# A Mamba2 and FP4 feed-forward layer on eight cores: halo columns copied by ScalarE, and another place for the first weight pieces of the third projection tile

**Trace summary.** One profiled execution on the slowest core, in us unless ns is written; L12 is line 12 of the kernel. 1 busy time (PEld: TensorE's weight loads), 2 busy tenths in 40 slices (PEclk: granted clock), 3 DMA queues, 4 the chain that ended last, 5 costly groups with the idle time before them and its releaser, 6 DMA issues.

```text
span 4155.0 us, 75414 instructions; the slowest of 8 cores (4132.7 to 4155.0 us)
## 1 busy us (share of the span) xinstructions
PE 3817.7 (92%) x21768; PEld 1923.8 (46%) x21768; DVE 2836.9 (68%) x5749; ACT 1481.5 (36%) x2547; POOL 1047.2 (25%) x1630
## 2 busy tenths in 40 slices
PE   0188999999999979999999799999999999999998
PEld 0033444444444456566666344444444444444443
DVE  2325887887877667677775567667667676676675
ACT  3365656666666545455554011111111111111110
POOL 0034555555455521112121111111111111111110
PEclk9999999999999989999999899999999999999999
DMA  9556555655555498866677733333333333333331
GB/s 192 153 170 212 175 162 160 180 161 163 178 157 154 140 168 173 192 167 156 158 160 165 148 86 93 96 82 92 90 83 97 93 87 97 86 94 96 86 83 50
DMA packets 722654, 554.07 MB, mean 133 GB/s; under 512 B 613584, under 2 KB 623104, under 8 KB 715984
## 3 DMA queue, kind: packets, MB, share of 16 engines
q1 hardware_dynamic: 656016, 342.70, 36.5%
q0 software_dynamic: 66240, 206.56, 14.7%
HBM read 227.67 MB, written 176.95 MB: 97 GB/s over the span
## 4 chain that ended last, share of the span: by engine, by line
PE 85%; SPq 4%; DMA 3%; issue 2%; DVE 1%; POOL 1%; ACT 1%; ACTq 0%; DVEq 0%; POOLq 0%
PE pm L815 19%; PE p_d L1607 15%; PE p_u L1593 14%; PE p_g L1585 14%; PE po L1347 10%; PE pc L827 5%; DMA wbuf<-out_proj_w 1%; PE pg L1340 1%; PE p_y L1304 1%; PE p_y L1306 1%; PE pseg L1288 1%; PE p_y L1310 1%; PE pst L1327 1%; SPq L1526 1%; SPq L1066 1%
## 5 line engine op out<-in xcount | busy, mean ns | idle before, releaser
L815 PE MATMUL pm<-xhT,wnt 128*128 128x512 bf16 x4224 | 959.9, 381 | 0.0
L1621 ACT ACTIVATE gs<-p_g 128x512 f32<-128x512 f32 (+1 forms) x384 | 215.7, 562 | 1627.0 <-PE p_g L1585 1595.9
L1593 PE MATMUL p_u<-wu,xq 128*128 128x512 bf16 (+1 forms) x3072 | 672.7, 362 | 13.3 <-DVE hb L1631 13.3
L1585 PE MATMUL p_g<-wg,xq 128*128 128x512 bf16 (+1 forms) x3072 | 671.1, 361 | 0.0
L815 PEld LDWEIGHTS pm<-xhT,wnt 128*128 128x128 bf16 x4224 | 414.8, 98 | 505.9 <-issue 12.8
L1607 PE MATMUL p_d<-wd,hqT 128*128 128x512 bf16 x2816 | 622.7, 381 | 21.5 <-DMA hqT<-hq 21.5
L1347 PE MATMUL po<-wot,g 128*128 128x512 bf16 x2048 | 475.1, 380 | 0.0
L1507 POOL TENSOR_TENSOR ptb<-ptb,ub 128x1024 f32<-128x1024 f32 x64 | 149.6, 2338 | 1211.0 <-DVE ptb L1656 1194.5
L1593 PEld LDWEIGHTS p_u<-wu,xq 128*128 128x128 bf16 x3072 | 300.7, 98 | 322.6 <-issue 15.9
L1585 PEld LDWEIGHTS p_g<-wg,xq 128*128 128x128 bf16 x3072 | 300.6, 98 | 308.3 <-issue 0.5
L1607 PEld LDWEIGHTS p_d<-wd,hqT 128*128 128x128 bf16 x2816 | 276.4, 98 | 357.6 <-issue 28.9
(11 more groups left out here) (145 smaller groups left out, 5050.8 us busy)
## 6 DMA issues: line engine op xcount, KB each, us to landing
s_xc<-xst POOLq DMA_DIRECT2D x272, 128.0 KB, 2.4
ubuf<-u SPq DMA_DIRECT2D x16, 2048.0 KB, 9.6
s_siluz<-zst POOLq DMA_DIRECT2D x256, 128.0 KB, 2.7
zl<-s_siluz SPq DMA_DIRECT2D x32, 1024.0 KB, 7.7
s_part<-pstg POOLq DMA_DIRECT2D x64, 512.0 KB, 6.2
ptb<-s_part POOLq DMA_DIRECT2D x64, 512.0 KB, 4.3
ub<-u POOLq DMA_DIRECT2D x64, 512.0 KB, 5.2
out<-ptb POOLq DMA_DIRECT2D x64, 512.0 KB, 3.0
```

The costliest lines, as they stand in the source:

```text
L815: i = tensor.matmul(pm[n % 4][:], wnt[:, k * F + f0: k * F + f0 + 128], xhT[t % 2][:, k * TILE:(k + 1) * TILE], start=(k == 0), stop=(k == ...
L1585: i = tensor.matmul(p_g[g % 2][:, 0:i1 - i0], x[:, k * TILE + xo: k * TILE + xo + 128], wgt_v[c][:, k, :], start=(k == 0), stop=(k == KD - 1))
L1593: i = tensor.matmul(p_u[g % 2][:, 0:i1 - i0], x[:, k * TILE + xo: k * TILE + xo + 128], wut_v[c][:, k, :], start=(k == 0), stop=(k == KD - 1))
L1621: scalar.activation(gs[g % 3][:, 0:i1 - i0], p_g[g % 2][:, 0:i1 - i0], AF.Silu).then_inc(gs_ok)
```

**Old kernel.**

- time, median of 2 runs: 4223.71 us (4158.68 to 4288.73)
- profiled execution: 4156.66 us, span 4155.0 us
- spans of the 8 cores: 4132.7 to 4155.0 us, granted clock 0.980 to 0.982
- TensorE busy, whole span: 3817.7 us (92%)
- VectorE, ScalarE, GpSimd busy: 68%, 36%, 25%
- 600 to 700 us: TensorE, VectorE, ScalarE, GpSimd busy: 100.00, 88.76, 61.40, 51.78 us
- chain that ended last: TensorE's share: 85%
- convolution (L827) waited for ScalarE's `preb` (L615), 200 to 1900 us: 55.7 us, 6 times, longest 21.5
- convolution waited for GpSimd's zeroing of the halo (L897): 22.2 us, 3 times, longest 7.7
- convolution waited for GpSimd's halo copy (L900): 1.5 us, once
- 16 projection matmuls, four of the convolution, at full clock: 3.62 us, 1.03 us
- halo copy, tail copy, zeroing on GpSimd, mean: 418, 490, 172 ns

**Computes.**

```python
x = L0_attn_u                                    # (32, 2048, 1024)
xn = layernorm(x)
x = x + mamba2(xn) + fp4_ffn(xn)

def mamba2(u):
    u = layernorm(u, x_norm_w, x_norm_b)
    z, xBC, dt_raw = split(u @ l2norm(in_proj_w).T * DIM ** -0.5)   # 2048, 2176, 16
    xBC = silu(causal_conv(xBC, conv_w, taps=4) + conv_b)  # needs the 3 tokens before, 0 at a start
    x, B, C = split(xBC)
    dt = softplus(dt_raw + dt_bias)
    y = chunk_scan(x, dt, -exp(A_log), B, C) + D * x
    g = rmsnorm(y * silu(z)) * rms_w
    return g @ l2norm(out_proj_w).T

def fp4_ffn(x):                                  # q: FP4 quantize + dequantize, blocks of 16
    h = silu(q(x) @ q(w_gate).T) * (q(x) @ q(w_up).T)
    return q(h) @ q(w_down).T
```

**Patch.** ScalarE takes over both small copies of each channel step: it writes the three halo columns of `preb` (from a zeroed tile `tailz` or from `tails`) ahead of its wait for the projection, and saves the last three columns straight from PSUM ahead of the large copy. GpSimd keeps its stores alone. In the third tile (`t = 2`) no weight piece stands ahead of the next tile's norm and codes, in the order of VectorE and of the transfers; all five stand behind them. Other tiles keep two ahead and three behind.

```diff
--- before.py
+++ after.py
@@ -286,6 +286,7 @@
     dt_mm, dt_ev, dt_st, p_mm, p_ev = (sem("dt_mm"), sem("dt_ev"), sem("dt_st"), sem("p_mm"),
                                        sem("p_ev"))
     hf_ok, tl_ok, cv_mm, cv_ev = sem("hf_ok"), sem("tl_ok"), sem("cv_mm"), sem("cv_ev")
+    tz_ok = sem("tz_ok")
     z_st = [sem(f"z_st{i}") for i in range(4)]
     x_st = [sem(f"x_st{i}") for i in range(4)]
     v_ld, sp_ok, cum_ok, ed_ok, ds_ok, w_ok, wt_mm, wt_ok, ds_st = (
@@ -406,6 +407,7 @@
         q1 = Quant(inR, inA, "q1", 1024)
         preb = [sb1(f"preb{i}", [128, TILE + 4], BF16) for i in range(3)]
         tails = sb1("tails", [128, NCT * 4], BF16)
+        tailz = sb1("tailz", [128, 4], BF16)
         zst = [sb1(f"zst{i}", [128, TILE], BF16) for i in range(4)]
         xst = [sb1(f"xst{i}", [128, TILE], BF16) for i in range(4)]
         dtstg = sb1("dtstg", [16, TILE])
@@ -430,10 +432,10 @@
             return range(lo, min(lo + 5, NU + 2)) if t >= 2 else range(0)
 
         def first_two(t):
-            return [u for u in w_steps(t)][:2]
+            return [u for u in w_steps(t)][:2] if t > 2 else []
 
         def later_ones(t):
-            return [u for u in w_steps(t)][2:]
+            return [u for u in w_steps(t)][len(first_two(t)):]
 
         def is_last(t):
             return t % 4 == 3
@@ -608,10 +610,19 @@
                     conv_out(t - 1, 16)
                 for i in range(NCT):
                     c, n = t * NCT + i, t * 33 + 2 * i
-                    scalar.wait_ge(p_mm, n + 1)
                     if c >= 3:
                         scalar.wait_ge(cv_mm, c - 2)
-                        scalar.wait_ge(tl_ok, c - 2)
+                    if t % 4 == 0:
+                        scalar.wait_ge(tz_ok, 1)
+                        scalar.activation(preb[c % 3][:, 0:3], tailz[:, 0:3], AF.Copy).then_inc(hf_ok)
+                    else:
+                        scalar.wait_ge(tl_ok, c - 16)
+                        scalar.activation(preb[c % 3][:, 0:3], tails[:, i * 4:i * 4 + 3],
+                                          AF.Copy).then_inc(hf_ok)
+                    scalar.wait_ge(p_mm, n + 1)
+                    scalar.wait_ge(hf_ok, c + 1)
+                    scalar.activation(tails[:, i * 4:i * 4 + 3], pm[n % 4][:, TILE - 3:TILE],
+                                      AF.Copy).then_inc(tl_ok)
                     scalar.activation(preb[c % 3][:, 3:3 + TILE], pm[n % 4][:],
                                       AF.Copy).then_inc(p_ev)
                     if i:
@@ -643,6 +654,8 @@
             conv_out(NT - 1, 16)
 
         def p1_vector(vector):
+            vector.memset(tailz[:], 0.0).then_inc(tz_ok)
+
             def norms(t):
                 vector.wait_ge(ln_acc, t + 1)
                 if t:
@@ -891,19 +904,6 @@
                     store_x(t - 1, 16)
                 for i in range(NCT):
                     c, n = t * NCT + i, t * 33 + 2 * i
-                    if c >= 3:
-                        gpsimd.wait_ge(cv_mm, c - 2)
-                    if t % 4 == 0:
-                        gpsimd.memset(preb[c % 3][:, 0:3], 0.0).then_inc(hf_ok)
-                    else:
-                        gpsimd.wait_ge(tl_ok, c - 16)
-                        gpsimd.tensor_copy(preb[c % 3][:, 0:3],
-                                           tails[:, i * 4:i * 4 + 3]).then_inc(hf_ok)
-                    gpsimd.wait_ge(p_ev, n + 1)
-                    if c >= NCT:
-                        gpsimd.wait_ge(hf_ok, c + 1)
-                    gpsimd.tensor_copy(tails[:, i * 4:i * 4 + 3],
-                                       preb[c % 3][:, TILE:TILE + 3]).then_inc(tl_ok)
                     if i:
                         store_x(t, i - 1)
                     if is_last(t) and i == 5:
```

**Outcome.** Change in run time: -0.93%.

| | before | after |
|---|---|---|
| recorded median | 4241.36 us (10 executions, 4153.46 to 4778.19) | 4254.24 us (12 executions, 4116.58 to 4855.05) |
| ratio, after to before | | 0.9907, 95% interval 0.9891 to 0.9923 |
| profile: spans of cores 4 to 7 | 4139.5 to 4146.0 us | 4082.8 to 4117.8 us |
| profile: granted clock of cores 4 to 7 | 0.980 to 0.981 | 0.984 to 0.988 |

About half of the executions of either kernel ran with the four cores of one die at a lower granted clock (0.868 to 0.869 on cores 0 to 3 in the profiled one of after, whose time is 4612.05 us); the ratio leaves them out, the recorded medians do not, and so the profile after is read here on core 5, against core 5 of the kernel before. By the ratio the change takes 0.93% off, 39 us of 4159.

A forecast was written before the change was run, and what follows sets the result against it. TensorE was taken to bound the projection pass, so only its stalls could be won. 4156.7 - 12.4 (third tile) - 30 (three halo waits) + 5 (ScalarE's copies) = 4119; predicted 4120 us, range 4095 to 4178.

The forecast's parts named there:

- Three waits at 10 us, 30 in all: First tiles of sequences 1 to 3: convolution's wait for GpSimd's halo zeroing, 7.7 us plus slower matmuls, goes; 30 us saved.
- The stores themselves would not stall anything: Behind GpSimd's decay stores: only stores wait, 12 us; four zst and xst buffers give 17 us, so no stall.
- The third tile, 12.4 us: Third tile: with the norm first, VectorE starts it at about 399, not 411.4 us; 12.4 us go, about 5 stay.
- No new lateness of VectorE in the tile after: Tile after the third: VectorE keeps the same work behind the norm, less the 6.4 us wait, so no new lateness.
- ScalarE's price, 5 us: Projection pass: two small activations a step, 0.19 us each, on ScalarE; 5 us set against the gain over the pass.
- The strongest way to the other side: Statistics and norm steps of all 16 tiles: ScalarE falls behind TensorE, 86 us lost, 4200 us, slower by 1%.

**Why the prediction was mostly right in its mechanisms and wrong in its number.**

- **Where the time comes from.** The change takes 0.93% off (ratio 0.9907, interval 0.9891 to 0.9923), 39 us, and the main cause is one thing: GpSimd no longer has the halo columns behind its block of 23 decay stores. In the first tile of sequences 1 to 3 these stores take 12 us of its queue, and the convolution waited 7.2 to 7.7 us for the three zeroed columns. With the copies on ScalarE alone those tiles fell from 84.1, 83.1 and 83.0 us to 73.8 or 73.9 each on core 5, 28.7 us; with the copies left on GpSimd and the stores spread two a step they fell to 73.83 as well, and the kernel took 0.9935 of the time before. With the copies alone moved the kernel took 0.9947 of the time before. So the cause is the block ahead of the copies; which engine makes them is one way to get out from behind it. The rest of the gain is the third tile, 11.4 us on core 5: the norm moved ahead of the weight pieces gives 0.9972 by itself.
- **Three waits at 10 us, 30 in all: right.** The sum took 7.7 us of waiting and 2.3 of slower matmuls for each. Measured on core 5: 10.3, 9.3 and 9.15, together 28.8. The second and third waits are a little shorter than the first, 7.20 and 7.65 us for 7.68.
- **The stores themselves would not stall anything: right for TensorE, but with less room than forecast.** The prediction set four buffers of `zst` and `xst`, 17 us at 4.3 us a step, against 12 us of delay. After the change TensorE has no wait in those tiles on cores 4 to 7. But ScalarE waited 0.88 us on one of them for a delayed store, so the 5 us of room that this comparison promised were used up there. With each of ScalarE's small copies done twice, ScalarE waited 2.67 us for such a store on core 6, and TensorE 1.80 us behind it.
- **The third tile, 12.4 us: right in kind and size, but not one number.** The forecast was that the norm moves up by the 6.4 us wait for a feed-forward piece and the 6 us of work on two. Core 5 gives 11.4 us, core 4 16.1; with the order of the weight pieces changed alone the tile took 78.6 and 81.6 us on cores 5 and 4 against 92.4 and 91.8. What is left goes with the time at which VectorE can begin on the last output weight piece: on core 4 that is 28.1 us into the tile and TensorE still waits 1.9 us, on core 5 31.5 us and 5.3 us. VectorE waits for that piece's load, 2.8 and 2.6 us.
- **No new lateness of VectorE in the tile after: wrong, though it cost little.** VectorE started the norm of the fourth tile 27.4 us into the tile on core 5 and 29.3 us on cores 4 and 7, for 21.2 us before. The slack in that tile took up most of this: TensorE did not wait on core 5, and 0.80 and 0.77 us on cores 4 and 7. With the order changed alone one core waited 2.23 us.
- **ScalarE's price, 5 us: too high.** The prediction took two activations at 0.19 us as 0.4 us of engine time a step. In a whole tile without waits the 34 small copies added 2.85 us to ScalarE's busy time, 0.17 us a step, since short activations overlap. It also feared the steps with statistics most, where it had ScalarE 0.5 us a step over TensorE's pace. In those steps of the fifth tile on core 5 ScalarE's large copies started 4.32 us apart, which is TensorE's step, and TensorE never waited. It waited only behind softplus, once in a sequence, 0.53 us, and the last tiles of the first three sequences grew by 0.56, 0.57 and 0.30 us. Where ScalarE was behind, its first pair of small copies stood 0.36 us ahead of the large one, and a second pair added 0.06 us.
- **The strongest way to the other side, ScalarE late in every tile and 4200 us: refuted.** From the fifth tile on, the tiles that are not a sequence's first or last took 73.61 or 73.62 us on cores 4 to 7 of both kernels.
- **The predicted number and its range: wrong.** 4120 us with a range of 4095 to 4178 stands against a recorded median of 4254.24. The step that failed is the sum's starting point: it took the profiled execution's 4156.7 us as the level at which the changed kernel would be measured, although the two times given for the kernel before were 4158.68 and 4288.73, with a median of 4223.71. The same series gives the kernel before 4241.36 us, 2% over that starting point. Both medians stand in gaps where no execution ended: of the changed kernel's twelve, six took 4116.58 to 4126.25 us, about where the sum put it, and the other six 4382.23 to 4855.05. The difference that the sum made, 37 us, is met by 39 from the ratio. Some of that is luck: on core 5 the tiles give 11.4 for 12.4 us, 28.8 for 30, and 1.4 to the other side for 5, errors that cancel in part. A range for an absolute time had to hold the spread of the times already on the page, 130 us, which was over three times the change forecast; the sum of the rows says nothing on that.

TensorE's clock took its share of every long wait: four convolution matmuls took 1.86 us and not 1.03 after the first of the pauses for GpSimd, 7.7 us long, and with the pause gone the granted clock from 535 to 610 us went from 0.93 to 1.00. The Trainium skill, on the page "TensorE: Matmul & The Clock Gate", Part 1, says that of the two levels, 1.2 and 2.4 GHz, the lower is the default and activity releases the higher. The trace agrees: full speed came back while matmuls ran without pause.

**What to carry to other kernels.**

Look in an engine's program order for what stands behind a burst: a 0.12 us memset cost 9 to 10 us each time because 23 stores of half a microsecond were issued ahead of it on the same engine. Either take the small thing that others wait for off that queue, or break the burst up; here both gave the same tiles, and only the first needs another engine's time. When work is put off, look at how late the engine reaches its next deadline, and not only at whether the others wait for it. Price a stall as its idle time and the slower matmuls behind it, and give an absolute time the range that the times at hand already have.

**What the runs showed of the hardware.**

- Short activations cost less than their durations. Copies of 3 columns last 0.17 to 0.23 us in the records, but 34 of them in a tile added only 2.85 us to ScalarE's busy time, 0.08 us each. In the doubled run, back to back, an activation started 0.05 to 0.07 us after a copy where both read PSUM, and 0.11 and 0.19 where one or both read SBUF. The Trainium skill, "ScalarE: Activation LUTs", section "What ACT_TABLE_LOAD costs", gives 186 ns + 0.833 ns an element for an activation with immediate scale and bias, and an overlap of about 93 ns between two. An estimate from that page is 188 ns for 3 columns; the rows show means of 203 ns for the halo copy and 176 for the tail copy, and in the doubled run an overlap of 0.10 to 0.12 us in three pairs of neighbours and none in the fourth (0.19 us long, the next 0.19 us behind it).
- Stores cost their issuer about half a microsecond each and in order, whatever waits behind: the 16 stores of 4 KB (`s_ec`) held GpSimd 8.0 us, one of 64 KB (`s_cum`) 0.54 us.
- The same 3-column copy (L900) took 0.42 us in the mean on GpSimd from 520 to 800 us, 0.20 us at its shortest and 1.09 us at its longest there, and up to 2.33 us in the whole pass (core 1 of the kernel before). What stretches it was not tried.
- The passes behind the projection pass vary by about as much as the experiments changed: from the last tile's first matmul to the end of core 5 it is 2773.6 us before, 2770.5 after, 2764.5 with the halo alone and 2789.6 with the stores spread. The reason was not tried; it is why the tiles' pitches, and not the spans, carry the sizes here.
